# Exponent banks of two heads with at most 256 queries, value products as own steps, and new orders of the loop and the first lists

**Trace summary.** The page is one execution under the profiler, slowest core; times in us unless marked ns, Lnnn a source line. Parts: engine busy times, 40 slices in busy tenths (PEclk is TensorE's granted clock), DMA queues, the critical chain, the costliest instruction groups (busy, mean ns, idle before and its releaser), DMA issues.

```text
span 1477.8 us, 25659 instructions
## 1 busy us (share of the span) xinstructions
PE 1320.9 (89%) x8082; PEld 599.4 (41%) x8144; DVE 1106.1 (75%) x2348; ACT 762.3 (52%) x1191; POOL 655.3 (44%) x1245
## 2 busy tenths in 40 slices
PE   0556879999999999999999999999999999999988
PEld 0324344434344444444353444444443534333322
DVE  2446677887888788888878888888888787747444
ACT  0332637374655646473746556464737465453432
POOL 5467547636363644536363636445363433321000
PEclk9657979999999999999999999999999999999989
DMA  5003021202030201202030202011020202020000
GB/s 126 8 8 55 4 47 27 38 9 57 10 55 1 59 5 34 28 19 44 8 55 8 55 1 58 5 34 28 19 44 8 50 9 49 10 49 9 1 8 8
DMA packets 39908, 42.58 MB, mean 29 GB/s; under 512 B 23040, under 2 KB 33664, under 8 KB 38272
## 3 DMA queue, kind: packets, MB, share of 16 engines
q1 hardware_dynamic: 35760, 37.71, 11.1%
q0 software_dynamic: 4096, 4.20, 3.6%
HBM read 27.87 MB, written 14.02 MB: 28 GB/s over the span
## 4 chain that ended last, share of the span: by engine, by line
PE 58%; DVE 20%; issue 8%; ACT 5%; POOL 2%; DVEq 1%; ACTq 0%; POOLq 0%
PE psum L552 55%; DVE hh L1289 4%; DVE nm L1164 3%; PE psum L558 2%; ACT pr L915 2%; DVE xg L1282 1%; PE psum L644 1%; POOL x L1327 1%; DVE st L1006 1%; DVE st L1004 1%; DVE dlt L1088 1%; DVE uT L1057 1%; DVE t L1159 1%; DVE mt L1105 1%; DVE mt L1129 1%
## 5 line engine op out<-in xcount | busy, mean ns | idle before, releaser
L1289 DVE TENSOR_TENSOR hh<-psum,sl 128x1024 f32<-128x1024 f32 x192 | 234.3, 1221 | 119.1 <-ACT sl L951 56.2
L951 ACT ACTIVATE sl<-psum 128x1024 f32<-128x1024 f32 x192 | 196.4, 1023 | 219.9 <-PE psum L552 206.0
L1164 DVE TENSOR_REDUCE nm<-psum 128x1 f32<-128x384 f32 (+3 forms) x352 | 210.5, 636 | 31.9 <-PE psum L552 31.1
L552 PE MATMUL psum<-xh,w 64*128 64x512 f32 x768 | 218.5, 642 | 9.2 <-DVE x L1190 5.7
L552 PE MATMUL psum<-xg,w 64*64 64x512 f32 (+1 forms) x1024 | 207.3, 617 | 4.9 <-DVE hh L1289 3.3
L915 ACT ACTIVATE pr<-psum 128x512 f32<-128x512 f32 (+1 forms) x352 | 171.8, 565 | 43.7 <-PE psum L552 42.4
L552 PE MATMUL psum<-hh,w 128*64 128x512 f32 x768 | 189.7, 601 | 0.0
L552 PE MATMUL psum<-maskb,identb 128*128 128x128 bf16 (+2 forms) x704 | 172.5, 245 | 9.2 <-issue 4.6
L1327 POOL DMA_INDIRECT x<-in_table,idxc x128 | 123.4, 964 | 41.9 <-issue 39.1
L552 PE MATMUL psum<-ks,qs 128*128 128x128 bf16 (+3 forms) x482 | 110.5, 301 | 9.8 <-DVE nm L1164 7.5
L552 PE MATMUL psum<-qs,ks 128*128 128x512 bf16 (+2 forms) x352 | 105.1, 346 | 14.5 <-ACT pr L915 8.1
(11 more groups left out here) (224 smaller groups left out, 2299.5 us busy)
## 6 DMA issues: line engine op xcount, KB each, us to landing
qs<-qscr SPq DMA_DIRECT2D x32, 256.0 KB
qscr<-qp SPq DMA_DIRECT2D x16, 384.0 KB, 2.5
qs<-qscr SPq DMA_DIRECT2D x32, 128.0 KB
out<-ot SPq DMA_DIRECT2D x32, 128.0 KB, 2.0
kscr<-kp SPq DMA_DIRECT2D x16, 192.0 KB, 2.7
ks<-kscr SPq DMA_DIRECT2D x16, 192.0 KB
x<-in_table,idxc POOLq DMA_INDIRECT x128, 3.4
ks<-kscr SPq DMA_DIRECT2D x16, 128.0 KB
```

Source lines behind the costliest of these rows:

```text
L552: return pe.matmul(out, lhsT, rhs, start=start, stop=stop, **k)
L951: act.activation(sl[:, u % 2, :, :], h1pair, ACT.Silu).then_inc(s["silu"], 1)
L1164: dve.tensor_reduce(out=nm[:, t, b * NH + h:b * NH + h + m], in_=sring[u % 2][:, 0:m * w].rearrange("p (h w) -> p h w", w=w), axis=AX, op= ...
L1289: tt(out=hh[:, k % 3, :, :], in0=h3pair, in1=sl[:, k % 2, :, :], op=ALU.mult).then_inc(s["hh"], 1)
```

**Old kernel.**

| what | value |
|---|---|
| time before, median of 3 runs (lowest to highest) | 1479.11 us (1479.02 to 1479.61) |
| the profiled execution's own time | 1479.69 us |
| its span from the first to the last instruction | 1477.8 us |
| mean granted PE clock, share of full speed | 0.961 |
| busy: PE / DVE / ACT / POOL | 1320.9 / 1106.1 / 762.3 / 655.3 us |
| score products into exponent banks, `ks,qs` forms | 482 recorded, 301 ns mean |
| mask products | 704, 245 ns mean |
| exponents on ACT (L915) | 352, 565 ns mean, 171.8 us busy |

**Task.**

```python
scores = jnp.einsum('bhtd,bhsd->bhts', q, k) / jnp.sqrt(jnp.float32(HD))
causal = jnp.tril(jnp.ones((Tx, Tx), dtype=bool))
scores = jnp.where(causal[None, None], scores, jnp.float32(-1e+30))
att = jax.nn.softmax(scores, axis=-1)
y = jnp.einsum('bhts,bhsd->bhtd', att, v).transpose(0, 2, 1, 3).reshape(Bx, Tx, Cx)
```

**Modification.** The exponent banks are cut anew: a bank holds two heads and at most 256 queries instead of one head and up to 512 (the last key block keeps four heads with 128). There are still 11 banks for each sequence, and the mask product is made only in the 7 of them that hold the diagonal block; its columns are the same in all. The value products become steps of their own, p0 to p7, which stand by themselves in PE's order. The exponents of the fourth key block are packed behind those of the second in the second `pr` buffer, and ACT's wait for a free buffer is set anew accordingly. The copy of `ybank` moves from b28 and b31 to p3 and p7. The orders of the loop (PE, ACT, DVE), the written-out first and last lists and the banks of their steps are written anew.

```diff
--- before.py
+++ after.py
-        SKEW = dict(f=0, g=1, m=2, q=2, b=3, a=4, e=4, h=4, x=5, c=5, d=5)
-
-
-
-        ORDER = ("x0 x1 b38 a32 m0 g1 a33 b39 m1 b5 c0 m2 m3 c1 b40 m4 g2 c2 x2 x3 m5 d1 d2 m6 x4 g3 m18 x5 m19 d3 "
-            "c3 g4 a34 c4 a35 g7 m7 c5 b41 m8 b6 b7 b8 x6 d4 b9 m11 b10 g8 b11 c6 b12 m9 d5 b13 m10 m12 b42 "
-            "c7 b14 g9 b15 b16 b17 d6 x7 b18 c8 b19 g5 b20 d7 d8 b21 a36 c9 e0 b43 g18 m13 e1 m14 g17 g6 b22 "
-            "f0 c10 d9 e2 g10 m15 c11 d10 e7 d11 c22 b23 e8 g19 c23 a37 q0 g11 g12 b24 a38 b25 b26 m16 g13 "
-            "e11 g14 g15 e12 b27 q1 q2 g16 q3 b28 e3 b29 b30 e4 h0 b31 q4 m17").split()
-
...
+        SKEW = dict(f=0, g=1, m=2, q=2, b=3, p=3, a=4, e=4, h=4, x=5, c=5, d=5)
+        ORDER = ("x0 x1 x2 b38 m0 g1 a32 b39 m1 b5 a33 c0 a34 c1 f0 g2 m2 c2 m3 m4 x3 b40 d1 x4 d2 m5 x5 b41 g3 c3 "
+            "m6 d3 m18 m19 c4 g4 a35 g7 m7 c5 m8 b6 b7 a36 b8 x6 d4 b9 c6 b10 m11 a37 b11 m9 d5 b12 m10 b13 "
+            "b42 g8 b14 b15 c7 b16 a38 m12 g9 b17 d6 b18 g5 b19 c8 m13 g18 b20 g17 x7 d7 d8 m14 b21 c9 e0 b43 "
+            "g6 e1 b22 g10 c10 d9 g19 e2 c11 d10 g11 d11 c22 g12 b23 c23 q0 g13 b24 e7 p0 m15 b25 g14 g15 m16 "
+            "e8 q1 g16 b26 p1 p2 e11 e12 p3 b27 q2 q3 b28 p4 e3 b29 b30 p5 m17 p6 e4 p7 q4 h0").split()
+
...
-        EXPS = [(f"b{23 + NT * b + t}", b, t, h, m) for b in range(2) for t in range(NT)
-                for m in [(1, 1, 2, 4)[t]] for h in range(0, NH, m)]
+        EXPS = [(f"b{23 + NT * b + t}", b, t, h, m, q, w) for b in range(2) for t in range(NT)
+                for m in [4 if t == 3 else 2] for h in range(0, NH, m)
+                for q, w in [((0, 256), (256, 256)), ((0, 256), (256, 128)), ((0, 256),), ((0, 128),)][t]]
...
-                7: [("c0", "c22"), ("b24", "b31")]}
+                7: [("c0", "c22"), ("p0", "p7")]}
...
-                    b23=[(0, "pexp", len(EXPS)), (1, "pexp", len(EXPS)), (5, "pexp", len(EXPS))], b24=[(7, "yT", 2)])
+                    b23=[(0, "pexp", len(EXPS)), (1, "pexp", len(EXPS)), (5, "pexp", len(EXPS))], p0=[(7, "yT", 2)])
...
         FILL = dict(
             PE=("g4.0 g7.0 g8.0 g9.0 g5.0 g6.0 g15.0 m0.0 m1.0 m2.0 m4.0 m7.0 m8.0 m11.0 m9.0 m10.0 g4.1 g7.1 g8.1 "
-                "g9.1 g5.1 g6.1 g15.1 q0.0 m0.1 q1.0 q2.0 q3.0 b5.0 m1.1 m2.1 m4.1 m7.1 m8.1 m11.1 m9.1 b6.0 b8.0 "
-                "m10.1 g4.2 b9.0 b10.0 b11.0 g7.2 g8.2 b12.0 b13.0 b14.0 b16.0 g9.2 b17.0 b18.0 g5.2 b19.0 b20.0 "
...
+                "g9.1 g5.1 g6.1 g15.1 q0.0 q1.0 q2.0 q3.0 b5.0 m0.1 m1.1 m2.1 m4.1 m7.1 m8.1 m11.1 m9.1 b6.0 b8.0 "
+                "m10.1 b9.0 g4.2 b10.0 g7.2 g8.2 b11.0 b12.0 b13.0 b14.0 b16.0 g9.2 g5.2 b17.0 b18.0 b19.0 b20.0 "
+                "b21.0 b22.0 g6.2 g15.2 b23.0 b24.0 q0.1 p0.0 b25.0 b26.0 q1.1 q2.1 p1.0 p2.0 p3.0 b27.0 q3.1 b28.0 "
+                "p4.0 b29.0 b30.0 p5.0 b5.1 p6.0 p7.0 m0.2 m1.2 m2.2 m4.2 a32.0 a33.0 a34.0 a35.0 m7.2 m8.2 m11.2 "
+                "m9.2 g4.3 b6.1 b8.1 g7.3 b9.1 m10.2 b10.1 b11.1 b12.1 g8.3 g9.3 b13.1 b14.1 b16.1 g5.3 b17.1 e0.0 "
+                "b18.1 b19.1 b20.1 b21.1 g6.3 e2.0 b22.1 m0.3 h0.0 b23.1 b24.1 p0.1 b25.1 b26.1 e3.0 p1.1 p2.1 p3.1 "
...
@@ -587,9 +592,10 @@
                 pe.wait_ge(s["pexp"], upto("pexp", n, len([x for x in EXPS if (x[1], x[2]) <= (b, t)])))
                 if t == 0 and b:
                     pe.wait_ge(s["yT"], upto("yT", n, 1))
+                at = 3 * P * (t == 3)
                 for h in range(NH):
                     last = mm(ybank[32 * h:32 * h + 32, t * P:T], va[:, t, b * NKV + h // 2, :],
-                              pr[:, k % 2, h, 0:T - t * P], start=t == 0, stop=t == NT - 1)
+                              pr[:, t % 2, h, at:at + T - t * P], start=t == 0, stop=t == NT - 1)
                 last.then_inc(s["pe_pv"], 1)
 
             def body(step, n):
@@ -705,26 +711,23 @@
                         pe.wait_ge(s["m_in"], upto("m_in", n, 16))
                         for name, value in behind(step, (0, 1, 5), n):
                             pe.wait_ge(s[name], value)
-                    if k == 24:
+                    for u, (_, b, t, h, m, q, w) in [x for x in enumerate(EXPS) if x[1][0] == step]:
+                        if u >= 3:
+                            pe.wait_ge(s["pexp"], upto("pexp", n, u - 2))
+                        for x in range(0, m, 2):
+                            last = mm(ering[u % 3][:, x * w:(x + 2) * w], ks[:, b * NKV + (h + x) // 2, t * P:(t + 1) * P],
+                                      qs[:, b * NH + h + x:b * NH + h + x + 2, t * P + q:t * P + q + w], start=x == 0,
+                                      stop=False, skip_group_check=True)
+                        if q == 0:
+                            ends = ering[u % 3][:, 0:m * w].rearrange("p (h w) -> p h w", w=w)[:, :, 0:P]
+                            last = mm(ends, identb[:, :], maskb[:, P:2 * P].unsqueeze(1).to_broadcast([P, m, P]),
+                                      start=False, skip_group_check=True)
+                        last.then_inc(s["pe_st"], 1)
+                if c == "p":
+                    if k == 0:
                         for name, value in before(step, 7, n):
                             pe.wait_ge(s[name], value)
-                    for u, (_, b, t, h, m) in [x for x in enumerate(EXPS) if x[1][0] == step]:
-                        if u >= 3:
-                            pe.wait_ge(s["pexp"], upto("pexp", n, u - 2))
-                        w = T - t * P
-                        wide = min(m, 2)
-                        for x in range(0, m, wide):
-                            mm(ering[u % 3][:, x * w:(x + wide) * w], ks[:, b * NKV + (h + x) // 2, t * P:(t + 1) * P],
-                               qs[:, b * NH + h + x:b * NH + h + x + wide, t * P:T], start=x == 0, stop=False,
-                               skip_group_check=True)
-                        ends = ering[u % 3][:, 0:m * w].rearrange("p (h w) -> p h w", w=w)[:, :, 0:P]
-                        last = mm(ends, identb[:, :], maskb[:, P:2 * P].unsqueeze(1).to_broadcast([P, m, P]),
-                                  start=False, skip_group_check=True)
-                        last.then_inc(s["pe_st"], 1)
-                    if k > 23:
-                        pv(n, k - 24)
-                if step == "b31":
-                    pv(n, 7)
+                    pv(n, k)
                 if step in ("a32", "a33"):
                     pe.wait_ge(s["yT"], upto("yT", n, k - 31))
                     four(step, n, lambda t: yT[:, k - 32, t * P:(t + 1) * P])
@@ -904,20 +907,18 @@
                 if c == "b" and 23 <= k <= 30:
                     q = k - 23
                     b, t = q // NT, q % NT
-                    if q == NT + 1:
-                        act.wait_ge(s["pe_pv"], upto("pe_pv", n, NT))
-                        act.activation(yT[:, 0, :], ybank[:, :], ACT.Copy).then_inc(s["yT"], 1)
-                    if q >= 2:
-                        act.wait_ge(s["pe_pv"], upto("pe_pv", n, q - 1))
-                    for u, (_, b, t, h, m) in [x for x in enumerate(EXPS) if x[1][0] == step]:
-                        w = T - t * P
+                    at = 3 * P * (t == 3)
+                    back = 2 if t % 2 == 0 else NT
+                    if q >= back:
+                        act.wait_ge(s["pe_pv"], upto("pe_pv", n, q - back + 1))
+                    for u, (_, b, t, h, m, q, w) in [x for x in enumerate(EXPS) if x[1][0] == step]:
                         act.wait_ge(s["pe_st"], upto("pe_st", n, u + 1))
-                        act.activation(pr[:, q % 2, h:h + m, 0:w],
+                        act.activation(pr[:, t % 2, h:h + m, at + q:at + q + w],
                                        ering[u % 3][:, 0:m * w].rearrange("p (h w) -> p h w", w=w),
                                        ACT.Exp).then_inc(s["pexp"], 1)
-                if step == "b31":
-                    act.wait_ge(s["pe_pv"], upto("pe_pv", n, 8))
-                    act.activation(yT[:, 1, :], ybank[:, :], ACT.Copy).then_inc(s["yT"], 1)
+                if step in ("p3", "p7"):
+                    act.wait_ge(s["pe_pv"], upto("pe_pv", n, k + 1))
+                    act.activation(yT[:, k // NT, :], ybank[:, :], ACT.Copy).then_inc(s["yT"], 1)
                 if step == "a34":
                     act.wait_ge(s["pe_tail"], upto("pe_tail", n, NTH[step]))
                     act.activation(ynT[:, :], misc[:, :], ACT.Copy).then_inc(s["ynT"], 1)
```

More of the change, by code:

```diff
@@ L162, in tower @@
         mscr = dram("mscr", [PIECES, 2 * NH, T], bf16)
-        SKEW = dict(f=0, g=1, m=2, q=2, b=3, a=4, e=4, h=4, x=5, c=5, d=5)
-        ORDER = ("x0 x1 b38 a32 m0 g1 a33 b39 m1 b5 c0 m2 m3 c1 b40 m4 g2 c2 x2 x3 m5 d1 d2 m6 x4 g3 m18 x5 m19 d3 "
[3 rows of a table removed]
-            "e11 g14 g15 e12 b27 q1 q2 g16 q3 b28 e3 b29 b30 e4 h0 b31 q4 m17").split()
[L180 to L185, removed]
+        SKEW = dict(f=0, g=1, m=2, q=2, b=3, p=3, a=4, e=4, h=4, x=5, c=5, d=5)
```

(22 more changed lines are left out.)

**Predicted.** The prediction took PE to bound the loop and summed 1479 - 6 (waits ahead of the value products) - 5 (denser first list) = 1468 us, with a range of 1447 to 1485 us.

**Outcome.** Slower: a run takes 1.7% more time than it did.

The changed kernel takes 1504.66 us (median of 4 runs, 1501.13 to 1505.62) against 1479.07 us before: a ratio of 1.0166, 95% interval 1.0152 to 1.0179, slower by 25.6 us. The forecast was 1468 us, with a range that ended at 1485.

A forecast was written before the change was run, and what follows sets the result against it.

The forecast's parts named there:

- PE bounds the loop: Middle of the loop: PE busy 88.18 of 90 us, so only less PE time or shorter PE waits can shorten it.
- Fewer, wider masks: Mask products in the exponent banks: half as many of twice the width, same columns, give next to nothing back.
- the wait for the ring of exponent banks: Fourth bank of the first key block: some 0.4 us waiting for ACT to empty the ring; most should stay.
- About 0.1 us of wait ahead of the value products: Seven places in a pair, estimated 0.7 us; own steps hide say 0.45 us, 6 us over some 14 pairs.
- The rest is the new order: What remains beside the exponent gain: the new order, allowed 5 us for a denser PE start in the first 100 us.
- a denser first list: First 100 us, PE busy 32.64 us at clock 0.78: starting PE denser may gain some microseconds, 5 us allowed.
- The strongest way to the other side: DVE or ACT result late: 0.9 us in ten passes, exponent gain lost, 1488 us; slower by over 0.2%: chance 0.21.

The follow-up runs named there:

- the exponent part alone: New exponent banks, value products as own steps and packed exponents, with every order and all step banks as in the kernel before: 1481.4 us, ratio 1.0008.

**Why the prediction was wrong.**

The main cause of the 25.6 us is the new order of the loop. It gives PE 3.1 us of new waits in each pass, and a pass takes 84.28 us instead of 81.36; over nine passes, one of them 2.6 us longer still, partly by a stretch at a lower clock, that is 28.9 us. Up to the second result 6.9 us more are lost, and 10.2 us come back between the last of these passes and the end.

The largest of the new waits, 1.48 us for DVE's read of the expert output, has its cause on POOL, and the new order of DVE's steps makes it larger. DVE's small routing products now run while POOL multiplies 128x512 tiles, and two of them take 1.17 and 1.19 us instead of 0.23. With POOL's three products cut to a quarter of their width (the rest of them left out), and every order left as changed, the wait vanished and the kernel took 1485.61 us. With POOL left alone and only DVE's read of the expert output put back ahead of its work on the first query product, 0.6 us of the wait stayed and the kernel took 1496.01 us. The Trainium skill states the rule, in "SBUF — State Buffer", section "Who interferes with whom": a DVE instruction with two SBUF inputs contends with a GpSimd instruction that reads SBUF; the port pair that they share is an exclusive lock, and the order of issue decides who blocks. By that rule, the trace agrees: both products end 0.07 to 0.09 us after the POOL product in which they began, while the read of the expert output, with one input from PSUM, took 0.69 us in the kernel before under the same POOL product.

Why the two engines meet now can be read from the orders and the trace, though it wasn't run alone: ACT makes the exponents that release POOL (step g14) ahead of the exponents of the fourth key block instead of behind them, and POOL starts 0.83 us into the routing step instead of 1.51 us, when that step had ended. Read so, an earlier result made the kernel slower.

The steps of the prediction, one by one:

- *PE bounds the loop, only its time and its waits count.* Right: in a pass PE is idle for 5.02 us instead of 1.83 and busy for 79.26 instead of 79.53. What it waits for is mostly a result of DVE.
- *Fewer, wider masks give next to nothing, and the wait for the ring of exponent banks stays.* Right. With the exponent part alone the kernel took 1481.4 us (ratio 1.0008, 0.9998 to 1.0017). The wait for the ring even grew, from 0.26 to 0.72 us a pass.
- *About 0.1 us of wait ahead of the value products, at seven places, of which own steps hide 0.45 us in a pass, 6 us in all.* Wrong. In the changed kernel the value products of the second key block start the same 0.31 us after the 512-column mask, though ACT had finished their exponents 3.1 us before (ACT's timeline, the row below: four exponents, the last done at 737.80; the value products start at 740.93). The 0.1 us is not a wait for ACT, and other work between can't hide it. It stands in the loop behind each mask whose next product has another tile shape (128*128 or 128*64 in the rows): below, a 256-column mask is followed after 0.11 us by a product of the same shape and after 0.20 us by one of 128*64.

```profile
736.16 1.64 ACT L916 ACTIVATE pr<-psum 128x512 f32<-128x512 f32 x4 [0.21 <-PE psum L557]
```

```profile
711.80 0.27 PE L557 MATMUL psum<-maskb,identb 128*128 128x256 bf16 x1
711.91 1.02 PE L557 MATMUL psum<-xT,proj 128*128 128x512 f32 x2
...
712.99 0.27 PE L557 MATMUL psum<-maskb,identb 128*128 128x256 bf16 x1
713.19 1.08 PE L557 MATMUL psum<-hh,w 128*64 128x512 f32 x4
```

- *The rest is the new order, and a denser first list may give 5 us.* This is the step that failed. The new order was given one term, for the first lists, which no row measured, and none for the ten passes of the loop. The first result left 7 us later, not 5 earlier, and with the first lists of before put back the kernel took 1503.9 us: in the end the first lists are worth under 1 us. The loop's order, with no term, cost 28.9 us over nine passes.
- *The strongest way to the other side: a result of DVE or ACT comes later than PE needs it, in every pass, 0.9 us each, 1488 us.* This is what happened, with two results of DVE and one of ACT; its size was off, 2.92 us in a pass instead of 0.9, the chance of 0.21 was low, and the range ended at 1485, below the 1488 us of this rival. The orders already showed places to look: DVE's read of the expert output (c23), which frees the bank of the second query product (q2), moves behind DVE's work on the first (q1), and less of PE's work stands between the state products (m4) and the gain product x4 that follows them in one bank. The banks follow from the orders: the transposed states (m8), directly ahead of the row maxima in both kernels, now fall into one of the two banks that these take. The windows of the kernel before showed the risk as well: PE busy for 88.18 of 90 us says that the old order had almost no wait left to lose, so a new order could win little there and easily lose.

When the three waits were taken away by other banks and by DVE's read of the expert output put ahead of its routing step, without touching POOL, only 1.65 of 3.13 us came back in a pass (1488.5 us): DVE was still late, and PE waited for its next results. With POOL's products short as well a pass took 80.64 us (1464.38 us), below the 81.36 of before. So these waits and what keeps DVE late are enough to account for the loss of the loop; how much the short products would give the kernel before stays open. What shortens the end by 10.2 us wasn't isolated; with the exponent part alone the end was 344.4 us, as before, so it comes from the orders as well. Which part of the new order makes the 6.9 us ahead of the second result stays open too; with the first lists of before that result left 2.8 us earlier.

**What to carry to other kernels.**

In a loop whose busiest engine is at 98%, an order set anew can be the main risk of a change, as it was here: go through each bank and buffer for its new previous user, and through each list for a read that moved behind something that waits. A wait that PE shows names the last link only; look at the durations on the engine that it waits for, since an instruction that is blocked by another engine counts as busy and shows no idle time. And before taking away one wait, ask whether the engine behind it is late as a whole, because then the wait only moves.

**What the runs showed of the hardware that was not expected.**

A DVE product of 128x64 values, 0.22 us alone, took up to 1.35 us beside POOL's products of 1.27 us (in the kernel with the three waits taken away), six times its own time, and was recorded as busy. In that kernel a reduction (128x64 to 128x8), which has one input, took its usual 0.22 us beside POOL's third product.

PE's granted clock was 1.00 throughout the loop before, but the changed kernel shows one stretch with a lower one, from its windows:

```profile
1032.00:1040.00 8.00, 6.74 (x47) 3.18 (x46) 6.52 (x12) 2.10 (x4) 6.29 (x9) 1.00 0.29 22
1040.00:1048.00 8.00, 7.55 (x50) 4.93 (x52) 5.36 (x11) 1.00 (x2) 3.07 (x12) 0.79 0.00 0
```

The mean of 0.79 over 8 us says that a part of them was at 1.2 GHz instead of 2.4; PE had been busy for 6.74 us of the 8 ahead of them. The pass that holds the drop took 86.87 us, 2.6 us more than the others. Not all of that is the clock: in this pass two DVE steps of 128x8 values took 0.81 and 0.51 us instead of 0.17, beside two other instructions of POOL, and PE waited 0.59 us for DVE's row maxima that came late by it. In the kernel with only DVE's read of the expert output put back, the pass with a like wait (0.58 us), at a clock of 1.00, took 84.38 us instead of 83.41. Of the experiments, those with passes of 82.63, 82.64 and (with the first lists of before) 84.27 us had one such drop or two in the loop; the one at 83.41 us, the one with the exponent part alone (81.40 us) and the one at 80.64 us had none.
